# Edge sums two edges to a matmul, and the take of the graph sums laid between VectorE's tables

**Profile.** One profiled execution on the slowest core, in us unless ns is written; L12 is line 12 of the kernel. 1 busy time (PEld: TensorE's weight loads), 2 busy tenths in 40 slices (PEclk: granted clock), 3 DMA queues, 4 the chain that ended last, 5 costly groups with the idle time before them and its releaser, 6 DMA issues.

```text
span 323.1 us, 8121 instructions
## 1 busy us (share of the span) xinstructions
PE 292.8 (91%) x3022; PEld 231.5 (72%) x3022; DVE 220.4 (68%) x453; ACT 149.9 (46%) x327; POOL 44.6 (14%) x88
## 2 busy tenths in 40 slices
PE   6977968999999999999999999999999999999710
PEld 2455857999999989899999964666658566666610
DVE  5645659999999999999998355544444424444682
ACT  1243552687886775665876855322233211011520
POOL 5550820101101110101110001222210000000001
PEclk9777997999999999799999999999999999999965
DMA  4443340335434442334443000000000000000022
GB/s 100 85 118 102 91 141 27 102 103 147 117 95 121 133 126 89 100 102 121 123 133 99 3 0 2 0 0 2 0 1 2 0 3 0 0 2 0 0 62 43
DMA packets 24626, 20.17 MB, mean 62 GB/s; under 512 B 9723, under 2 KB 23606, under 8 KB 24589
## 3 DMA queue, kind: packets, MB, share of 16 engines
q1 hardware_dynamic: 19919, 14.95, 17.2%
q0 software_dynamic: 2176, 4.06, 4.5%
q10 hardware_dynamic: 2494, 0.65, 1.1%
HBM read 18.83 MB, written 0.80 MB: 61 GB/s over the span
## 4 chain that ended last, share of the span: by engine, by line
PE 72%; DVE 14%; DMA 5%; ACT 2%; issue 2%; POOL 2%; POOLq 0%; SPq 0%; DVEq 0%
PE PS L1453 19%; PE PS L1349 15%; PE PS L1358 11%; PE PS L1311 10%; PE PS L1494 6%; PE PS L1498 5%; DVE work L721 3%; DMA big<-in_dst,big 2%; POOL big L448 2%; DVE work L786 2%; DMA big<-in_dst 2%; PE PS L1483 2%; PE PS L1512 1%; DVE rdeg L721 1%; ACT big L1074 1%
## 5 line engine op out<-in xcount | busy, mean ns | idle before, releaser
L1074 ACT ACTIVATE big<-PS 128x500 f16<-128x500 f32 (+2 forms) x163 | 83.1, 571 | 47.4 <-PE PS L1311 47.0
L1453 PE MATMUL PS<-big,work 125*128 125x500 f16 (+1 forms) x350 | 69.4, 350 | 0.1
L1349 PE MATMUL PS<-work 128*64 128x25 f32 x1000 | 67.7, 218 | 1.0 <-DMA work<-in_edge_attr 1.0
L1349 PEld LDWEIGHTS PS<-work 128*64 128x64 f32 x1000 | 62.4, 138 | 7.3 <-issue 2.6
L721 DVE TENSOR_TENSOR work<-rdeg 128x2016 bf16<-128x2016 bf16 (+1 forms) x50 | 62.6, 1267 | 2.0 <-PE PS L1311 0.6
L1453 PEld LDWEIGHTS PS<-big,work 125*128 125x128 f16 x350 | 31.7, 96 | 31.8 <-issue 0.6
L1358 PE MATMUL PS<-work,big 125*125 125x129 f16 x625 | 43.3, 228 | 0.0
L1358 PEld LDWEIGHTS PS<-work,big 125*125 125x125 f16 x625 | 41.2, 144 | 0.2
L1311 PE MATMUL PS<-work 128*128 128x125 bf16 x424 | 32.4, 221 | 3.4 <-DVE work L721 3.4
L721 DVE TENSOR_TENSOR rdeg<-rdeg 128x2016 bf16<-128x2016 bf16 (+1 forms) x26 | 30.5, 1172 | 2.4 <-ACT rdeg L1024 0.5
L1192 ACT ACTIVATE work<-PS 125x512 f32<-125x512 f32 (+1 forms) x14 | 7.7, 551 | 49.8 <-PE PS L1498 48.3
(11 more groups left out here) (190 smaller groups left out, 288.7 us busy)
## 6 DMA issues: line engine op xcount, KB each, us to landing
work<-in_edge_attr SPq DMA_DIRECT2D x101, 128.0 KB, 2.2
work<-in_edge_attr POOLq DMA_DIRECT2D x24, 128.0 KB, 3.1
out<-work SPq DMA_DIRECT2D x1, 500.0 KB
X<-in_x ACTq DMA_DIRECT2D x1, 406.2 KB
X<-in_x SPq DMA_DIRECT2D x1, 375.0 KB
out<-work SPq DMA_DIRECT2D x1, 250.0 KB
big<-in_dst SPq DMA_DIRECT2D x1, 207.5 KB
big<-in_L_gnn_W_ih SPq DMA_DIRECT2D x2, 96.0 KB
```

Source lines behind the costliest of these rows:

```text
L1074: act.activation(a3_unit(it, u, n), bank(UBANK[(it * SU + u) % 5], n * P).rearrange("p (g s d) -> p s g d", g=n, d=GD), ACT.Copy).then_inc ...
L1349: ins = mm(PS[H:128, 5, s * SD:(s + 1) * SD], ering[:, s, c, :], one_e[:, s, c, :], start=(c == 0), stop=(c == SC - 1))
L1453: ins = mm(bank(S % 2, w), parts(S // NT, s, s + 1)[0:P, 0, :], a3_tile(t, s)[0:P], start=(s == 0), stop=(s == NB - 1))
```

**Starting point.**

| | before |
|---|---|
| median of 3 runs | 324.75 us (322.45 to 325.33) |
| profiled execution | 324.85 us, span 323.1 us |
| TensorE matmul busy | 292.8 us (91%) |
| VectorE busy | 220.4 us (68%); 17.12 of 18 us from 76 to 94 us |
| ScalarE busy | 149.9 us (46%) |
| chain that ended last | PE 72%, DVE 14%, DMA 5% |
| mean granted TensorE clock | 0.948 |

**Task.**

```python
# layer 0: mean of the neighbours' x @ W.T, added to x, then a layer norm
x = layernorm(x + segment_sum((x @ W.T)[src], dst) / max(count, 1))
# layer 1: two rounds of message passing with a GRU
for t in range(2):
    a = concat([h[dst], h[src], e], axis=1) @ W_msg[t] + b_msg[t]
    act = segment_sum(a, dst) / max(deg, 1)
    h = gru_cell(act, h, W_ih[t], W_hh[t], b_ih[t], b_hh[t])
out = layernorm(x + h)
```

**Modification.** An edge matmul now takes two of the four edge rows at once: weights of 128 columns in place of 64, and 50 moving columns in place of 25. Only two of the four quarters of the result are wanted: ScalarE copies one to HE and VectorE adds the other (`edge_add`, once a step). The edge matmuls of a step stand in two parts right behind the tables 1 and 2, and the second graph block moves from behind table 2 to behind table 3. The tables 4, 5 and the next step's 0 follow each other with no edge matmuls between them. VectorE's take is spread over its tables 0 to 4 and written without the `gsum` buffer; the graph sums alternate between PSUM banks 4 and 7. ScalarE copies the edge sums behind unit 8 and takes the square root before unit 9, and normalizes one step later.

```diff
+GBANK = (4, 7, 4, 7, 4, 7, 4, 7, 4, 7, 4, 7, 7)
+        def edge_half(w, ns):
+            return PS[w * H:(w + 1) * H, 5, 0:ns * 2 * SD].rearrange("p (s w d) -> p s w d", w=2, d=SD)[:, :, w, :]
...
             def edge_features(it, first, end):
-                if first == 0:
-                    pe.wait_ge(esum_free, it + 1)
-                pe.wait_ge(onee_ready, it * 2 + (end - 1) // 5 + 1)
+                if it and first == 0:
+                    pe.wait_ge(esum_free, it)
+                pe.wait_ge(onee_ready, it * 2 + (first >= SHOT) + 1)
                 for s in range(first, end):
                     pe.wait_ge(e_in[s], it * 16 + 16)
-                    for c in range(SC):
-                        ins = mm(PS[H:128, 5, s * SD:(s + 1) * SD], ering[:, s, c, :], one_e[:, s, c, :],
-                                 start=(c == 0), stop=(c == SC - 1))
+                    for c in range(0, SC, 2):
+                        ins = mm(bank(5)[:, s * 2 * SD:(s + 1) * 2 * SD],
+                                 ering[:, s, c:c + 2, :].rearrange("p c f -> p (c f)"),
+                                 one_e[:, s, c:c + 2, :].rearrange("p c d -> p (c d)"), start=(c == 0), stop=(c == SC - 2))
                     ins.then_inc(e_used, 1)
...
             def build_step(it, ng, ns):        # TensorE
                 adjacency(it, 0, ng)
                 pe.wait_ge(unit_free, it * SU + 5)
                 gcn_block(it - 1, 0)
                 adjacency(it, 1, ng)
-                edge_features(it, 0, 3)
+                edge_features(it, 0, min(SHOT, ns))
                 adjacency(it, 2, ng)
-                gcn_block(it - 1, 1)
+                if ns > SHOT:
+                    edge_features(it, SHOT, SS)
                 adjacency(it, 3, ng)
-                edge_features(it, 3, min(6, ns))
-                adjacency(it, 4, ng)
-                if ns > 5:
-                    edge_features(it, 6, 8)
-                adjacency(it, 5, ng)
-                if ns > 5:
-                    edge_features(it, 8, SS)
...
+                gcn_block(it - 1, 1)
+                adjacency(it, 4, ng)
+                adjacency(it, 5, ng)
...
+            def edge_add(it, ns):              # VectorE
+                mine = HE[H:128, it * STEP:it * STEP + ns * SD].rearrange("p (s d) -> p s d", d=SD)
+                dve.wait_ge(esum_copied, it + 1)
+                v.tensor_tensor(mine, mine, edge_half(1, ns), ALU.add).then_inc(esum_free, 1)
...
-                if it >= 2 and i == 0:
-                    gcn_take(it - 2)
-                if it >= 2 and i == 4:
-                    gcn_scale(it - 2)
+                if it >= 2 and i < 5:
+                    (take_count, take_inverse, take_high, take_low, take_moments)[i](it - 2)
+                if it >= 3 and i == 2:
+                    scale_inverse(it - 3)
+                if it >= 3 and i == 3:
+                    scale_mean(it - 3)
...
             def more_codes(it, u):             # ScalarE
-                if it >= 2 and u == 0:
-                    gcn_std(it - 2)
-                if it >= 2 and u == (9 if it < ITS else 6):
-                    gcn_norm(it - 2)
+                if it >= 3 and u == 6:
+                    gcn_norm(it - 3)
+                if it >= 2 and u == (9 if it < ITS else 6):
+                    gcn_std(it - 2)
...
             def build_step(it, units, ng, ns): # ScalarE
-                edge_sums(it, ns)
+                    if u == (8 if 0 < it < ITS else units - 1):
+                        edge_sums(it, ns)
```

**Outcome.** Slower: a run takes 9.2% more time than it did.

The changed kernel takes 356.49 us (median of 4 runs, 351.30 to 362.66) against 325.04 us before: 1.092 times the time, 95% interval 1.084 to 1.099. The runs after differ by 11 us among themselves; the profiled one is the longest of them (362.66 us), so differences at full clock are read from single steps of it and not from its span.

A forecast was written before the change was run, and what follows sets the result against it. TensorE bounds the steps at 11.22 us; less 0.5 saved, plus 1.8 waiting, about 12.4 us, some 10 us more over ten steps, about 3 us coming back: 332 us, with 320 to 340 holding 8 times in 10.

The forecast's parts named there:

- the order of the work: Steps: tables 4, 5 and next 0 back to back, then the graph block waits; slower by over 1%: chance 0.66.
- the clock: Steps: idle time each step may also pull the granted clock down now and then; no time given.
- The size of the edge matmuls: Edge matmuls of a step: 40 records at 115 ns cost 4.6 us instead of 5.1, saving only 0.5 us.
- The wait for ScalarE's unit copies: Graph block after tables 4, 5, 0: ScalarE needs about 3.35 us from table 4, so TensorE stands 1.8 us each step.
- the wait for VectorE: VectorE gains little, add and split take costing about what hidden gaps return; two 0.7 us waits for it come back.
- The length of a step: Each step: 11.22 - 0.5 + 1.8, about 12.4 us; 0.9 to 1.2 us more in ten steps, some 10 us.
- The 3 us that were to come back: About 3 us regained: 0.5 us each in the first and last steps, and two 0.7 us waits for VectorE.
- The way to the other side: Wide loads costing no more than narrow: edge matmuls 2.5 us, steps about 10.2 us, 313 us; faster by over 1%: 0.2.

**Why the prediction was wrong.**

The prediction said slower, for the order of the work, at 332 us with a range up to 340. The time was 356.5 us. The direction was right, and so was the kind of reason, the order of the work; but one wait was overlooked, the clock was not priced, and the first and last steps, which were to get shorter, got longer.

**Main cause.** The change makes TensorE stand idle 2.2 us in each of the steps 3 to 11, and the idle time takes the granted clock down as well. The idle time comes from where the edge sums are copied: ScalarE copies them behind unit 8, VectorE adds the other half behind that copy and ahead of table 0, and TensorE waits for table 0, while the sums had been ready for nearly 3 us. With the copy two units earlier, and nothing else changed, the kernel took 335.7 us: 20.8 of the 31.4 us lost came back. Of these some 8 us are the shorter steps (12.51 to 11.70 us, ten times). The rest, some 13 us, fits what the clock cost: 12 us came back when the idle time alone was filled with matmuls of constants (344.5 us).

**The size of the edge matmuls: right in kind, too small.** It said that two edges at once halve the matmuls but save only 0.5 us a step, since a load of 128 columns in f32 takes about twice one of 64. The wide records stand 111 ns apart, the narrow ones 64, which saves 0.66 us a step. Another 0.36 us comes from the tables' matmuls ahead of them, which take 0.44 us to the next start in place of 0.54: about 1.0 us in all. The Trainium skill (TensorE: Matmul & The Clock Gate, LDWEIGHTS) has the time of a load go with the number of its columns; its formula gives 107 ns for 128 columns and 53 ns for 64, as estimates. The trace agrees for 128, with 111 ns from record to record, and is longer for 64, with 64 ns. The section of the Trainium skill on Fast Weight Load, on the same page, has that fast load only for weights that are not f32, and 128 of them. The trace agrees on the type: with 128 columns in bf16 a matmul starts every 57 ns. It differs on the number: the graph blocks, with weights of 125 columns in f16, start one every 59 ns.

**The wait for ScalarE's unit copies: right in kind, but second in line.** It said that three tables' matmuls in a row outrun ScalarE and that TensorE then stands 1.8 us at the graph block. In the changed kernel the longer wait at table 0 hides that one. With the edge copy moved two units up it came out: 1.17 us, and 2.95 us from table 4's matmuls to the graph block (the forecast's 3.35 us less 0.35 us for the edge copy would be 3.0). In the kernel of before with only the late edge matmuls moved ahead it was 1.48 us a step, and the kernel took 342.9 us.

**The step that failed first: the wait for VectorE.** It said that VectorE gains little and costs little, and let the two waits of 0.7 us that TensorE had for it come back. VectorE's busy time is indeed the same (220.4 and 220.8 us). But the forecast priced VectorE by its work and did not follow what its first instruction of a step waits for. Table 0's matmuls start 3.35 us after table 4's, where the forecast had the graph block, and the wait leaves 2.19 us idle in one piece.

**The length of a step came out by luck.** By the forecast's own terms, 11.22 - 0.5 + 1.8, it is 12.5 us, 1.3 us more than before, and not the 12.4 us and 0.9 to 1.2 us that it went on with; ten steps cost 13 us and not 10. The measured step at full clock is 12.51 us, but by two errors that cancel: TensorE's own work fell by 1.0 us and not 0.5, and from start to start it stands 2.3 us (3.35 less 1.03 us of matmuls) and not 1.8, at table 0 and not at the graph block.

**The step that failed most: the clock.** It said that idle time may pull the clock down now and then, and put no time beside it. Filling that idle stretch with 32 matmuls of constants gave steps of the same 12.51 us without one fall, and 344.5 us: the falls cost 12 us in the median run. In the profiled run six of the ten steps 2 to 11 had one. This is the largest part of the 24.5 us between forecast and result.

**The 3 us that were to come back did not.** Of these, 0.5 us was meant for each of the first and last steps. In step 0 the edge matmuls now ask for their edges earlier than they land (3.77 us of wait against 0.96). Steps 0 and 1 together took 47.3 us in the profiled run, partly at the lower clock (0.54 from 50 to 64 us), and 41.1 us with the idle stretch filled, against 37.0 us before. At the last table 0 TensorE waits 2.72 us. VectorE there needs first ScalarE's square root, taken behind unit 8 and the edge copy, and then does the add; with the edge copy two units earlier the root alone still made a wait of 2.18 us. Putting all edge matmuls and adds back to the old places, at the ends as well, gave 323.0 us, against 330.1 us with the ends left as changed.

**The way to the other side,** 313 us if wide loads cost no more than narrow ones, did not come: they cost 111 ns.

The sum, from the changed kernel's 356.5 us down: 12 us is the clock (344.5 with the idle time filled), 9 us the wait for the edge copy (335.7 with the copy earlier), and some 13 us the burst at the end of each step and the earlier edge matmuls in the first two (323.0 with the old places everywhere). By the traces about 9 us of these 13 are in the steps 2 to 11 (121.7 us with the copy earlier, 112.7 us with the old places) and about 4 us in the steps 0 and 1. What is left of the change is 1.4 us faster than before (324.4 us beside it), although TensorE's own work is about 1.0 us a step less: in that kernel VectorE is busy 17.6 of 18 us.

**What to carry to other kernels.**

When an engine's queue gets an instruction that waits for another engine, all that stands behind it in the queue waits too (here VectorE's add waited 1.62 us for ScalarE, and table 0 started only behind it): place a cheap add behind the table that everyone needs, or its input's copy earlier. Matmuls that need no fresh copy are the buffer between a burst and the work that waits for it; moving them ahead to make one long block cost more here (17 us in the kernel of before) than their own shortening can give (about 1.0 us a step). Idle time of 2.2 us a step was paid twice here, once as time and once as clock.

**What was not expected of the hardware.**

The granted clock fell after idle stretches of 2.19 us in six of ten steps. With the edge copy two units earlier, waits of 0.5 and 0.67 us a step (once 0.99 and 0.47 us, once 0.51, 1.10 and 0.82 us) brought it down in none of the steps 2 to 11 of the profiled run; yet one other run of that kernel, of which there is no trace, took 505.5 us at a mean clock of 0.544. With 0.66 and 0.82 us a step it fell once in the profiled run, for about 10 us. Short waits are not safe either: in the kernel of before it fell for about 3 us behind a wait of 0.69 us, as the stretch from 132 to 136 us shows (granted clock 0.57):

```profile
132.00:136.00 4.00, 3.85 (x40) 0.57 0.50 146
```

One fall can be short (14.0 to 14.2 us for a step of 12.51) or long (all in the changed kernel): the step of 19.97 us ran at the lower level for about 13 us, though TensorE had no gap within it once the graph block had begun. Which of the two comes is not settled by these runs. The changed kernel's own times, which spread over 11 us, go with the mean clock of each run: 0.918 for the shortest, 0.892 for the longest.
